# One tangent for the shared gate, five PSUM banks for the second group's experts and a new order of all engines in a gated cross-attention and mixture-of-experts block

### Which function is being tuned?

```python
# x, ctx: (64, 64, 256); 16 heads of 16; 16 experts of 128, top 4; shared expert of 704
x = x + tanh(g_xattn) * mha(layernorm(x), ctx, ctx)          # causal, softmax
h = layernorm(x)
probs = softmax(h @ w_router)
topk_w, topk_ids = top_k(probs, 4)
combine = sum(one_hot(topk_ids) * topk_w / sum(topk_w))      # (tokens, 16)
act = silu(h @ w_gate[e]) * (h @ w_up[e]) * combine[:, e]    # for all 16 experts
moe_out = sum_e act @ w_down[e]
shared = (silu(h @ w_sh_gate) * (h @ w_sh_up)) @ w_sh_down
x = x + tanh(g_ffn) * (moe_out + sigmoid(h @ w_sh_expert_gate) * shared)
```

### What was edited?

- Routing: the shared expert's gate, sigmoid(z), was an exponential of -z (together with the routing's), one added and a reciprocal. It becomes 0.25 tanh(z/2) + 0.25 (half of the sigmoid, as before), with a tangent of its own on ScalarE; VectorE has two small operations fewer for each pair.
- The units of the second group's experts (28 to 43) turn through five banks: the three before and two of attention's. Units 0 to 27 keep three.
- A new order on all engines, and other numbers of fillers (79 before, 73 after).
- The routing weights lie in DRAM as one table for both groups, so a spread load reads rows of 256 in a table with rows of 512. The tiles of the hidden parts are laid out anew, with the same four places.

The branches for units of both groups at once are in the source but not used: `NARROW` is 22, so the units and their sequence are those of before. `CENTER_ON_POOL` is 4, so that branch isn't used either.

```diff
     "PE":
         "mask:0 queries:0 score:0 queries:1 mask:1 score:1 turn0:0 turn1:0 value0:0 value1:0 turn0:1 turn1:1 "
-        "value0:1 value1:1 project:0 route:0 project:1 queries:2 gate_up:0 route:1 gate_up:1 weigh:0 "
-        "gate_up:2 weigh:1 mask:2 score:2 gate_up:3 down:0 gate_up:4 turn0:2 down:1 turn1:2 value0:2 value1:2 "
...
-        "down:36 gate_up:41 gate_up:42 down:37 gate_up:43 down:38 down:39 down:40 down:41 down:42 down:43",
+        "value0:1 value1:1 project:0 queries:2 route:0 project:1 route:1 gate_up:0 weigh:0 gate_up:1 weigh:1 "
+        "mask:2 score:2 gate_up:2 gate_up:3 gate_up:4 down:0 turn0:2 down:1 turn1:2 gate_up:5 value0:2 "
+        "value1:2 down:2 gate_up:6 gate_up:7 down:3 project:2 down:4 queries:3 route:2 gate_up:8 down:5 "
...
+        "weigh:3 gate_up:26 down:21 gate_up:27 down:22 down:23 down:24 down:25 down:26 down:27 gate_up:28 "
+        "gate_up:29 gate_up:30 gate_up:31 gate_up:32 gate_up:33 gate_up:34 down:28 down:29 down:30 gate_up:35 "
+        "down:31 gate_up:36 down:32 gate_up:37 gate_up:38 down:33 gate_up:39 down:34 gate_up:40 down:35 "
+        "gate_up:41 gate_up:42 down:36 down:37 gate_up:43 down:38 down:39 down:40 down:41 down:42 down:43",
...
     "SP":
-        "x:0 x:1 x:2 keys:1 weights:0 gates:0 values:0 weights:1 values:1 weights:2 route:0 weights:3 "
-        "weights:4 values:2 x:3 weights:5 weights:6 keys:2 weights:7 weights:8 keys:3 weights:9 weights:10 "
...
+        "x:0 x:1 gates:0 weights:0 keys:1 values:0 x:2 route:0 values:1 weights:1 weights:2 weights:3 "
+        "weights:4 weights:5 values:2 keys:2 weights:6 weights:7 weights:8 x:3 combine:0 keys:3 weights:9 "
+        "weights:10 values:3 weights:11 spread:0 weights:12 weights:13 weights:14 spread:1 weights:15 "
+        "weights:16 weights:17 weights:18 weights:19 spread:2 weights:20 spread:3 weights:21 combine:1 "
...
     "Pool":
-        "masks:0 fills:0 root1:0 root1:1 root1:2 shift1:0 pack:0 shift1:1 pack:1 root2:0 weights:0 root2:1 "
-        "weights:1 pack:2 weights:2 weights:3 weights:4 root1:3 weights:5 weights:6 weights:7 shift0:2 "
...
+        "masks:0 root1:0 root1:1 fills:0 shift1:0 pack:0 shift1:1 root1:2 pack:1 root2:0 weights:0 root2:1 "
+        "pack:2 weights:1 weights:2 weights:3 weights:4 weights:5 weights:6 shift0:2 shift1:2 root1:3 "
+        "weights:7 weights:8 root2:2 weigh:6 weigh:7 weights:9 weights:10 weights:11 weigh:8 pack:3 "
...
     "ACT":
-        "query_copy:0 copy1:0 query_copy:1 exp0:0 weights:0 copy1:1 exp1:0 turned0:0 gates:0 turned1:0 exp0:1 "
-        "weights:1 exp1:1 turned0:1 weights:2 turned1:1 weights:3 hidden_hi:0 weights:4 hidden_copy:0 "
...
-        "hi:40 act:42 act:43 hi:41 hi:42 hi:43",
+        "query_copy:0 weights:0 copy1:0 query_copy:1 exp0:0 copy1:1 exp1:0 turned0:0 exp0:1 gates:0 turned1:0 "
+        "exp1:1 weights:1 turned0:1 turned1:1 weights:2 weights:3 hidden_hi:0 hidden_copy:0 hidden_hi:1 "
...
     "DVE":
-        "norm1:0 center1:0 norm1:1 norm1:2 center1:1 max0:0 shift0:0 max1:0 center1:2 max0:1 shift0:1 max1:1 "
-        "weights:0 scale0:0 scale1:0 weights:1 residual:0 weights:2 scale0:1 scale1:1 center2:0 residual:1 "
-        "hidden_in:0 weights:3 center2:1 weights:4 norm1:3 hidden_in:1 choose:0 combine:0 choose:1 gated:0 "
...
+        "weights:0 scale1:0 center1:2 residual:0 weights:1 scale0:1 scale1:1 center2:0 residual:1 hidden_in:0 "
+        "weights:2 center2:1 choose:0 hidden_in:1 combine:0 weights:3 choose:1 combine:1 gated:0 weights:4 "
+        "up:0 gated:1 weights:5 up:1 lo:0 max0:2 weights:6 lo:1 gated:2 max1:2 norm1:3 up:2 gated:3 weights:7 "
+        "lo:2 gated:4 up:3 up:4 weights:8 center1:3 lo:3 lo:4 scale0:2 scale1:2 gated:5 residual:2 weights:9 "
+        "up:5 center2:2 gated:6 weights:10 lo:5 gated:7 weights:11 up:6 choose:2 lo:6 up:7 gate_sums:0 lo:7 "
...
-WARM = {("start", 0): 21, ("queries", 0): 6, ("score", 0): 8, ("turn0", 0): 8, ("value0", 0): 2, ("value1", 0): 2, ("turn0", 1): 5, ("turn1", 1): 4, ("value1", 1): 7, ("project", 0): 8, ("project", 1): 8}
+WARM = {("start", 0): 21, ("queries", 0): 6, ("score", 0): 3, ("turn0", 0): 4, ("value0", 0): 3, ("value1", 0): 1, ("project", 0): 12, ("turn0", 1): 4, ("turn1", 1): 3, ("value1", 1): 5, ("project", 1): 11}
...
+def gate_up_banks(n):
+
+    if both(n):
+        return (("att", 0), ("att", 1)) if (n - JOINT) % 2 == 0 else (("ffn", 0), ("ffn", 1))
+    if n < JOINT:
+        return (("ffn", (2, 0, 1)[n % 3]),)
+    return ((("ffn", 2), ("att", 0), ("att", 1), ("ffn", 0), ("ffn", 1))[(n - LAST_NARROW) % 5],)
+
+
...
-        exponent = sb("exponent", [128, COMBINE])
-        exped = sb("exped", [128, COMBINE])
+        replaced = sb("replaced", [128, COMBINE + 8 - TOP_K])
+        exponent = sb("exponent", [128, EXPERTS])
+        exped = sb("exped", [128, EXPERTS])
+        shared_tanh = sb("shared_tanh", [128, 1])
         chosen = sb("chosen", [128, EXPERTS])
         weighed = sb("weighed", [128, EXPERTS])
-        sums = sb("sums", [128, 2])
-        inv_sums = sb("inv_sums", [128, 2])
...
-            def load_spread(g, quad):
-                sp.wait_ge(combine_stored, 16 * (g + 1))
-                after(sp, weighted, QUAD * (QUADS * g + quad - RING + 1))
-                rows = combine_dram[g, quad * QUAD:(quad + 1) * QUAD, :].rearrange("e t -> (e t)")
-                sp.dma_start(spread[:, quad % RING, :, :].rearrange("p e t -> p (e t)"),
-                             rows.unsqueeze(0).broadcast_to([128, QUAD * GROUP]))\
-                    .then_inc(spread_loaded[quad % RING], 16)
+            def load_spread(load):
+                units = SPREADS[load]
+                g, tokens = UNITS[units[0]][0], tokens_of(units[0])
+                expert = UNITS[units[0]][1] - SHARED_CHUNKS
+                sp.wait_ge(combine_stored, 16 * (1 if g == 0 else 2))
+                if load >= RING:
+                    sp.wait_ge(weighted, expert_count(SPREADS[load - RING][-1]))
+                first = first_token(units[0])
+                rows = combine_dram[expert:expert + len(units), first:first + tokens]
+                sp.dma_start(spread[:, load % RING, 0:len(units) * tokens].rearrange("p (e t) -> p e t", t=tokens),
+                             rows.unsqueeze(0).broadcast_to([128, len(units), tokens]))\
...
             def route_exp(p):
-                sc.wait_ge(route_step, 4 * (p + 1))
+                sc.wait_ge(route_step, 4 * p + 3)
+                after(sc, combined, 5 * p)
+                nc.scalar.activation(shared_tanh[:, :], logits[:, EXPERTS:COMBINE], ACT.Tanh, scale=0.5)\
+                    .then_inc(exps_made, 1)
                 nc.scalar.activation(exped[:, :], exponent[:, :], ACT.Exp).then_inc(exps_made, 1)
...
             def choose(p):
                 ve.wait_ge(routed, p + 1)
-                after(ve, combined, 6 * p)
+                after(ve, combined, 5 * p)
+                after(ve, exps_made, 2 * p)
                 if p == 0:
                     ve.wait_ge(fills_made, 1)
-                nc.vector.tensor_copy(logits[:, 0:EXPERTS], banks(p)["logits"][:, 0:EXPERTS])
-                nc.vector.tensor_scalar(exponent[:, EXPERTS:COMBINE], banks(p)["logits"][:, EXPERTS:COMBINE],
-                                        -1.0, None, ALU.mult).then_inc(logits_copied, 1)
+                nc.vector.tensor_copy(logits[:, 0:COMBINE], banks(p)["logits"]).then_inc(logits_copied, 1)
                 ve.wait_ge(logits_copied, p + 1)
                 nc.vector.max(top8[:, :], logits[:, 0:EXPERTS]).then_inc(route_step, 1)
                 ve.wait_ge(route_step, 4 * p + 1)
-                nc.vector.tensor_scalar(exponent[:, 0:EXPERTS], logits[:, 0:EXPERTS], top8[:, 0:1],
+                nc.vector.tensor_scalar(exponent[:, :], logits[:, 0:EXPERTS], top8[:, 0:1],
                                         None, ALU.subtract).then_inc(route_step, 1)
                 nc.vector.tensor_copy(top_k[:, 0:TOP_K], top8[:, 0:TOP_K]).then_inc(route_step, 1)
                 ve.wait_ge(route_step, 4 * p + 3)
...
             def combine_weights(p):
-                ve.wait_ge(combined, 6 * p + 1)
-                ve.wait_ge(exps_made, p + 1)
+                ve.wait_ge(combined, 5 * p + 1)
+                ve.wait_ge(exps_made, 2 * (p + 1))
                 nc.vector.scalar_tensor_tensor(
-                    out=weighed[:, :], in0=exped[:, 0:EXPERTS], scalar=1.0, in1=chosen[:, :],
-                    op0=ALU.mult, op1=ALU.mult, accum_out=sums[:, 0:1]).then_inc(combined, 1)
-                nc.vector.tensor_scalar(sums[:, 1:2], exped[:, EXPERTS:COMBINE], 1.0, None, ALU.add)\
-                    .then_inc(combined, 1)
-                ve.wait_ge(combined, 6 * p + 3)
+                    out=weighed[:, :], in0=exped[:, :], scalar=1.0, in1=chosen[:, :],
+                    op0=ALU.mult, op1=ALU.mult, accum_out=sums[:, :]).then_inc(combined, 1)
```

(187 more changed lines are left out.)

59 lines of the change are left out of this document (31 added, 28 removed), and 68 rows, old and new, of the table ORDER.

### What did one profiled run look like?

How to read it: one execution, slowest core, us unless ns; L and a number is a source line. 1 busy time by engine, 2 the same in 40 slices (tenths; PEclk the granted TensorE clock), 3 DMA queues, 4 the chain that set the end, 5 groups by cost and what they waited for, 6 DMA issues and landing times.

```text
span 135.3 us, 3280 instructions; the slowest of 8 cores (133.4 to 135.3 us)
## 1 busy us (share of the span) xinstructions
PE 125.4 (93%) x1199; PEld 116.4 (86%) x1199; DVE 99.2 (73%) x290; ACT 65.3 (48%) x157; POOL 59.6 (44%) x86
## 2 busy tenths in 40 slices
PE   6997966797999898999999999999999999999991
PEld 4656854794989787999899999999999999999991
DVE  1588779989999999878996867748756546555572
ACT  0547864446992849837725652433333243243230
POOL 5315534942592588874429593000133242424400
PEclk9999999999999999999999999999999999999999
DMA  3879966668949981760491000004700400500002
GB/s 98 148 184 308 290 185 173 142 176 206 297 93 188 300 323 54 199 191 7 78 252 63 0 0 0 5 5 136 256 6 0 155 0 0 160 2 0 0 0 78
DMA packets 8772, 16.09 MB, mean 119 GB/s; under 512 B 1234, under 2 KB 4532, under 8 KB 8756
## 3 DMA queue, kind: packets, MB, share of 16 engines
q1 hardware_dynamic: 8180, 15.62, 40.7%
q10 hardware_dynamic: 576, 0.26, 1.5%
HBM read 15.32 MB, written 0.56 MB: 117 GB/s over the span
## 4 chain that ended last, share of the span: by engine, by line
PE 65%; DVE 16%; DMA 7%; SPq 5%; issue 3%; ACT 2%; DVEq 0%
PE ffn_ps L835 17%; PE ffn_ps L837 16%; PE ffn_ps L836 16%; DMA raw<-in_weights 7%; PE att_ps L835 4%; PE att_ps L836 4%; PE att_ps L837 4%; DVE w_lo L727 4%; SPq L325 2%; DVE x_norm L673 1%; SPq L337 1%; PE att_ps L875 1%; DVE row_max L632 1%; DVE ffn_ps L763 1%; DVE stats L607 1%
## 5 line engine op out<-in xcount | busy, mean ns | idle before, releaser
L835 PE MATMUL ffn_ps<-x2t_hi,w_hi 128*128 128x256 f32 x172 | 49.5, 288 | 0.7 <-DVE x2t_lo L679 0.6
L837 PE MATMUL ffn_ps<-x2t_hi,w_lo 128*128 128x256 f32 x172 | 48.4, 281 | 0.0
L836 PE MATMUL ffn_ps<-x2t_lo,w_hi 128*128 128x256 f32 x172 | 48.4, 281 | 0.0
L454 POOL TENSOR_TENSOR act<-act,spread 128x256 f32<-128x256 f32 x31 | 23.8, 768 | 43.2 <-DVE act L734 41.4
L835 PEld LDWEIGHTS ffn_ps<-x2t_hi,w_hi 128*128 128x128 f32 x172 | 32.4, 188 | 1.7 <-issue 1.5
L837 PEld LDWEIGHTS ffn_ps<-x2t_hi,w_lo 128*128 128x128 f32 x172 | 32.4, 188 | 0.0
L836 PEld LDWEIGHTS ffn_ps<-x2t_lo,w_hi 128*128 128x128 f32 x172 | 32.4, 188 | 0.0
L571 ACT ACTIVATE h_hi<-ffn_ps 128x256 fp32r<-128x256 f32 (+1 forms) x43 | 16.4, 382 | 25.2 <-DVE ffn_ps L763 24.9
L564 ACT ACTIVATE act<-ffn_ps 128x256 f32<-128x256 f32 (+1 forms) x44 | 16.7, 383 | 20.5 <-PE ffn_ps L837 19.6
L763 DVE SCALAR_TENSOR_TENSOR ffn_ps<-act,ffn_ps 128x256 f32<-128x256 f32 (+1 forms) x43 | 18.1, 424 | 8.4 <-POOL act L454 8.2
L734 DVE SCALAR_TENSOR_TENSOR act<-act,ffn_ps 128x256 f32<-128x256 f32 (+1 forms) x44 | 18.2, 415 | 8.1 <-ACT act L564 7.8
(11 more groups left out here) (114 smaller groups left out, 185.1 us busy)
## 6 DMA issues: line engine op xcount, KB each, us to landing
raw<-in_weights SPq DMA_DIRECT2D x21, 384.0 KB, 6.6
spread<-combine_rows SPq DMA_DIRECT2D x8, 512.0 KB, 5.2
v_raw<-in_values SPq DMA_DIRECT2D x4, 264.0 KB, 7.2
k_block<-in_keys SPq DMA_DIRECT2D x12, 64.0 KB, 3.5
resid<-in_x SPq DMA_DIRECT2D x4, 128.0 KB, 3.8
out<-resid SPq DMA_DIRECT2D x4, 128.0 KB, 2.8
k_block<-in_keys ACTq DMA_DIRECT2D x4, 64.0 KB, 4.3
raw<-in_last_gate_up SPq DMA_DIRECT2D x1, 128.0 KB, 4.8
```

Source lines behind the costliest of these rows:

```text
L454: nc.gpsimd.tensor_tensor(act[:, n % ACTS, :], act[:, n % ACTS, :], spread[:, quad % RING, e % QUAD, :], ALU.mult).then_inc(weighted, 1)
L835: nc.tensor.matmul(out_ap, a_hi, b_hi, start=first, stop=False, skip_group_check=True)
L836: nc.tensor.matmul(out_ap, a_hi, b_lo, start=False, stop=False, skip_group_check=True)
L837: return nc.tensor.matmul(out_ap, a_lo, b_hi, start=False, stop=last, skip_group_check=True)
```

### How long did it take before?

| | |
|---|---|
| time, median of 3 runs | 137.62 us (136.64 to 138.18) |
| profiled execution | 137.07 us, span of its slowest core 135.3 us |
| spans of the 8 cores | 133.4 to 135.3 us |
| TensorE busy | 125.4 us (93%), granted clock 9 of 9 in all 40 slices |
| VectorE, ScalarE, GpSimd busy | 99.2, 65.3, 59.6 us |
| chain that ended last | TensorE 65%, VectorE 16%, DMA 7% |

### What happened to the run time?

New time over old: 1.031, so slower.

The changed kernel is slower: 141.78 us against 137.45 us, ratio 1.031 with a 95% interval of 1.0216 to 1.0405. The prediction, 136.3 us in 134.7 to 137.9 us, missed the direction. Each ratio in this document leaves out the runs of a kernel that took over 1.5% longer than its fastest or in which the cores of one die were over 1% slower than those of the other at a lower clock.

The account below looks back on a forecast made before the run. TensorE, without idle time from 56 us, was taken to set the end. Earlier start 0.8, routing product already behind it 0.5, tangent 0.3, less 0.3 for moved low parts: 1.3 us, 137.6 to 136.3 us (134.7 to 137.9 us).

Parts of the forecast that it names:

- the attention chain: Ahead of the last copy of turned probabilities: the third weights' copy moves behind it, which gains about 1 us.
- a start 0.8 us earlier: First gate-and-up product, 25.91 us before: net of attention chain, moved weight work, first choice, routing product and fillers, about 0.8 us.
- late weights and fewer fillers, 2 us of gaps, 139.5 us: Ahead of 56 us: early weight copy on ScalarE, late weights, fewer fillers; TensorE gaps 2 us; slower by over 1%: 0.16.
- The five banks: Gate-and-up products of the second group's experts: seven may run ahead of the first weighted one; gain 0.
- The one tangent: Routing on VectorE: two operations of 0.15 us or so fewer per pair, 0.3 us for two routings on the path.

### Why was the prediction wrong?

**Main cause.** The change moves the first 384 KB load of weights ahead of the second pair's keys on SyncE's queue, from 4.8 to 2.1 us on the core that ends last after the change, into the time in which the first pair's keys are fetched on ScalarE's queue. The two fetches share the DMA engines. TensorE then waits up to 3.5 us for the keys (at most 0.7 us before) and on seven of eight cores loses its clock, down to 0.50 (1.2 GHz), until past 19 us on that core. That this one move does it was shown both ways: made alone in the kernel before, it gave a ratio of 1.0288 (1.0212 to 1.0364), against 1.031 for the whole change; taken back in the changed kernel, it left 1.0105 (1.0056 to 1.0154). The Trainium skill says in "DMA: Bandwidth & Descriptors", section "Issuing engines are not separate DMA queues", that DMAs run on the same 16 DMA engines and interleave, whichever engine started them; the trace agrees, with keys issued by 3.36 us and used at 10.78 us on the core where the DMA share was 0.93 between 8 and 12 us.

**The step that failed.** The prediction gave the attention chain 1 us and the first gate-and-up product a start 0.8 us earlier, from one late wait (1.13 us for the turned probabilities behind a copy of weights). It read what stood late in that chain and not what the new first entries of the queue would do at its head, where its sum had no term. The wait that it did read was also one core's: in the kernel before the slowest core waited 1.13 us ahead of the last value products, one other core 0.7 us, and the other six not at all. The first gate-and-up product came at 30.62 instead of 24.93 us on the core that ends last after the change, 5.7 us later, and its span grew by 6.0 us. The head of the span is a place without slack: its input is a DMA that even before landed up to 0.7 us after it was wanted.

**The way to the other side that was named.** The prediction gave "late weights and fewer fillers, 2 us of gaps, 139.5 us" as the strongest way to be slower. The gap was real, but it came from late keys and not late weights: ScalarE's early copy ran at 10.09 us, still ahead of the keys at 10.78 us. And the prediction left the clock out. With the gap filled by 30 more filler matmuls the clock stayed full and the first gate-and-up product of that core came 3 us earlier at the same start of its scores; the whole kernel was then at 1.0203 (1.0121 to 1.0285), because the lateness itself stays and the fillers delay the cores whose keys were in time.

**Fewer fillers.** The forecast way to be slower named fewer fillers as well. Putting all fillers of before into the changed kernel gave 1.0348 (1.0252 to 1.0443), so they were not the cause. (In that run the clock fell on four cores at 24 to 36 us too, where the changed kernel's 12 and 11 fillers behind the first two projections hold it.) Once the keys were in time, a second gap of TensorE, up to 2.6 us behind a ScalarE that stood at the early copy of the weights, came with a lost clock on three cores. With that copy further back and eight fillers each behind the first scores and the first turn, the clock stayed full on all cores up to 48 us and the kernel came level with before at its best, 0.9998 (0.9945 to 1.005). Six of its ten runs were still at 138.05 to 139.46 us. In the one of them that was traced the slowest core lost its clock at 50 to 54 us, behind a wait of 2.39 us for a hidden part, whose routing weights GpSimd had waited for; before, TensorE has no such wait on any core. This second cost of the new order was in the prediction neither.

**The gain that was forecast.** A gain of the size that was summed was there, under the loss, but not shown to be made of its terms. With the first load of weights and its copy put back, the cores that kept a mean clock of 0.995 or more in ten runs had a median span of 132.9 us, against 134.2 us for such cores of the kernel before: 1.3 us, as much as had been summed. The earlier start of the first gate-and-up product, forecast at 0.8 us, was 0.4 us on the five cores of that kernel's trace with a full clock up to there (median 24.5 us against 24.9 us on the eight cores before). With the copy further back and more fillers it was gone (24.1 to 25.8 us against 24.0 to 25.9 us before). In the changed kernel the one core with a full clock took 17.1 us from its first scores to that product, within the 16.4 to 18.4 us of the eight cores before. With the load, the copy and the fillers mended and the routing table stored for each group as before, the kernel took 0.9942 (0.9913 to 0.9971) of the time of before, about 0.8 us less of 136.8 us. What kept it from more was not tested. One candidate is the wait for the hidden part, 0.7 to 1.7 us on every core there: the first load of spread routing weights is issued about 4 us earlier than before, among loads of weights, but used 10.0 to 11.2 us after its issue and not 7.5 to 8.2 us, so it comes no earlier for an order that wants it earlier. In the changed kernel itself this wait was 2.4 us on the slowest core.

**What held.** The five banks for the second group's experts were given a gain of 0: TensorE shows 32.00 of 32.00 us busy from 64 to 96 us on the slowest core before and after, and 36.00 of 36.00 from 96 to 132 us, so there was no wait to remove; no run tried the banks alone. The one tangent took two operations from each routing: VectorE had 282 instructions instead of 290 and 98.3 us instead of 99.2 us busy. What this is worth in time (0.3 us was forecast) no run shows.

### What carries over to other kernels?

Read the head of the span as its own stage: list which transfers the first product on the critical engine needs, how late they land, and what the new order issues while they are in flight, on any queue. A large load that is moved forward to be early delays small ones that are needed first, and beside the wait it can cost the TensorE clock of the stretch behind it. Look at all cores and at all runs: here one core was 2.8 us faster and another 6.0 us slower with the same program, and that other core took 140.5, 137.8, 135.6 and 132.0 us in the four runs of it. A wait that is read on the slowest core alone may stand on that core only.

### What did the runs show of the hardware?

- The same program met the load's effect very differently on the cores of one chip: the wait for the same keys was 0.8 us on one core and 3.5 us on another, in one execution.
- A wait of 2.30 us left a core with a mean clock of 0.987 over the span, one of 1.5 us left 0.975; one of 3.50 us left 0.50 from 10 to 19 us and 0.964 in the mean. But in the kernel before with the load moved, a core with 2.4 us of wait kept 0.998. The length of the gap alone does not tell whether the clock falls.
- On the core that ended last after the change the scores started 3.7 us and the first gate-and-up product 5.7 us later than before. With the scores as late but the clock held by fillers, that product came 3.0 us earlier: the clock's loss was nearly as dear there as the wait itself.
